# Cross-attention on one core: where in a slot the turned row maxima stand on TensorE

## What was changed

In the slot t = 4 the turning of the batch's first maxima, with its waits, goes from the slot's end to ahead of the weighing. In the slot t = 0 the turning of the previous batch's second maxima goes from behind the third row scores to between the weighing and those row scores. The other lines of the diff are only moved with them; the order of all else on TensorE, and every other engine's program, stay. After the last batch the order stays as it was.

```diff
                         select(b - 1)
 
-                    if t >= 6:
-                        weigh(b, s, t - 6, first)
-                    elif not first:
-                        weigh(b - 1, 1 - s, t + PAIRS - 6, False)
-                    row_scores(i, s, t, 2, first)
-
-                    if t == 0 and not first:
-                        if b > 1:
-                            pe.wait_ge(out_taken, b - 1)
-                        turn_maxima(b - 1, 1)
-                    if t == 1:
-                        if not first:
-                            pe.wait_ge(mT_ready, 4 * b)
-                        values(s, 0)
-                    if t == 3 and masked and not last:
-                        pe.wait_ge(krest_ready, SB * (b + 1) + 3)
-                        sum_penalties(b + 1)
                     if t == 4:
                         if last:
                             pe.wait_ge(mT_ready, 4 * b - 2)
@@
                         else:
                             pe.wait_ge(krest_ready, SB * (b + 1) + 3)
                         turn_maxima(b, 0)
+                    if t >= 6:
+                        weigh(b, s, t - 6, first)
+                    elif not first:
+                        weigh(b - 1, 1 - s, t + PAIRS - 6, False)
+                    if t == 0 and not first:
+                        if b > 1:
+                            pe.wait_ge(out_taken, b - 1)
+                        turn_maxima(b - 1, 1)
+                    row_scores(i, s, t, 2, first)
+
+                    if t == 1:
+                        if not first:
+                            pe.wait_ge(mT_ready, 4 * b)
+                        values(s, 0)
+                    if t == 3 and masked and not last:
+                        pe.wait_ge(krest_ready, SB * (b + 1) + 3)
+                        sum_penalties(b + 1)
                     if t == 7 and not first:
                         project(b - 1)
```

## The program it belongs to

```python
x = x + tanh(g_xattn[0]) * xattn0(layernorm(x), ctx, ctx, mask)
x = x + tanh(g_ffn[0])   * ffn0(layernorm(x))
x = x + tanh(g_xattn[1]) * xattn1(layernorm(x), ctx, ctx)
x = x + tanh(g_ffn[1])   * ffn1(layernorm(x))

# cross-attention, per batch
q, k, v = split(query @ qw.T + qb), split(key @ kw.T + kb), split(value @ vw.T + vb)
scores = einsum('bhqd,bhkd->bhqk', q * 8 ** -0.5, k)     # masked: -1e9
probs  = softmax(scores, axis=-1)
out    = einsum('bhqk,bhkd->bhqd', probs, v) @ ow.T + ob
```

## Baseline

| | us |
|---|---|
| median of 3 runs (2293.64 to 2294.78) | 2293.9 |
| the profiled execution's own time | 2297.11 |
| its span in the profile | 2295.1 |
| TensorE matmuls busy | 2113.2 (92%) |
| VectorE busy | 1566.4 (68%) |
| ScalarE busy | 1335.3 (58%) |
| GpSimd busy | 827.4 (36%) |

### Its profile

The page is one execution under the profiler, slowest core; times in us unless marked ns, Lnnn a source line. Parts: engine busy times, 40 slices in busy tenths (PEclk is TensorE's granted clock), DMA queues, the critical chain, the costliest instruction groups (busy, mean ns, idle before and its releaser), DMA issues. The chain is left out here.

```text
span 2295.1 us, 76576 instructions
## 1 busy us (share of the span) xinstructions
PE 2113.2 (92%) x30372; PEld 1499.5 (65%) x30374; DVE 1566.4 (68%) x4611; ACT 1335.3 (58%) x2314; POOL 827.4 (36%) x697
## 2 busy tenths in 40 slices
PE   4999999999999999979977779999999999999699
PEld 2577767777777777659864347666667767666455
DVE  3777777777777766647744557777777777777567
ACT  2566666666666666632222247767777777777454
POOL 4555555555555555205520222222223223222100
PEclk7999999999999999989977879999999999999889
DMA  5755555555555555310000155445544554554100
GB/s 149 169 146 143 143 141 143 144 145 144 143 143 140 144 138 140 72 34 1 0 18 0 53 137 146 114 109 123 142 115 109 142 130 109 124 140 104 76 8 11
DMA packets 88404, 248.77 MB, mean 108 GB/s; under 512 B 17680, under 2 KB 20152, under 8 KB 87888
## 3 DMA queue, kind: packets, MB, share of 16 engines
q1 hardware_dynamic: 79504, 198.66, 36.0%
q10 hardware_dynamic: 8640, 46.08, 7.0%
HBM read 90.48 MB, written 0.92 MB: 40 GB/s over the span
## 5 line engine op out<-in xcount | busy, mean ns | idle before, releaser
L843 DVE CUSTOM_DVE_ANT_0 p_scratch<-p_row_ps,p_maskb 128x500 f32<-128x500 f32 x768 | 503.2, 674 | 244.4 <-issue 235.0
L845 DVE TENSOR_REDUCE p_mxp<-p_row_ps 128x1 f32<-128x500 f32 x768 | 496.4, 674 | 186.3 <-PE p_row_ps L565 184.3
L588 PEld LDWEIGHTS p_sT_ps<-p_qpack,p_kpack 128*128 128x128 bf16 (+1 forms) x6144 | 440.5, 100 | 223.8 <-issue 57.6
L565 PE MATMUL p_row_ps<-p_kpack,p_qpack 128*128 128x500 bf16 x1536 | 547.9, 381 | 34.6 <-DVE p_mxp L845 14.4
L588 PE MATMUL p_sT_ps<-p_qpack,p_kpack 128*128 128x112 bf16 (+1 forms) x6144 | 548.0, 213 | 14.5 <-ACT p_qpack L761 10.8
L729 ACT ACTIVATE p_pT<-p_sT_ps 128x896 f32<-128x896 f32 x512 | 468.9, 916 | 65.9 <-PE p_sT_ps L588 58.0
L471 POOL TENSOR_TENSOR p_kpart<-p_krest,p_zero 128x500 bf16<-128x500 f32 x192 | 197.0, 1026 | 643.0 <-DVE p_krest L868 642.8
L604 PE MATMUL p_pv_ps<-p_pT,p_vx 128*32 128x112 f32 (+1 forms) x12288 | 405.9, 263 | 8.4 <-issue 7.4
L604 PEld LDWEIGHTS p_pv_ps<-p_pT,p_vx 128*32 128x32 f32 (+1 forms) x12288 | 285.8, 109 | 50.7 <-issue 8.9
L584 PE MATMUL p_sT_ps<-p_pen,identb 128*128 128x448 bf16 (+2 forms) x1024 | 284.3, 306 | 13.2 <-ACT p_qpack L761 10.6
L731 ACT ACTIVATE p_pT<-p_sT_ps 128x448 f32<-128x448 f32 x512 | 278.1, 543 | 0.0
(11 more groups left out here) (239 smaller groups left out, 2327.6 us busy)
## 6 DMA issues: line engine op xcount, KB each, us to landing
p_kpack<-p_kpart SPq DMA_DIRECT2D x768, 187.5 KB, 6.3
x_ctxT<-in_ctxT ACTq DMA_DIRECT2D x60, 750.0 KB, 7.4
p_maskb<-in_mask SPq DMA_DIRECT2D x64, 328.1 KB
p_maskT<-in_maskT SPq DMA_DIRECT2D x32, 336.0 KB, 7.0
e_w<-in_w SPq DMA_DIRECT2D x2, 2048.0 KB
x_ctxT<-in_ctxT SPq DMA_DIRECT2D x2, 1500.0 KB
p_kpack<-p_ones SPq DMA_DIRECT2D x8, 375.0 KB
p_qstack<-p_kpack SPq DMA_DIRECT2D x24, 112.0 KB, 2.3
```

Source lines behind the costliest of these rows:

```text
L565: pe.matmul(row_ps[:, (SB * t + k) % 2, 0:SW], qpack[:, s, t, :, :].rearrange("x h q -> x (h q)"), kpack[:, s, t, k * SW:(k + 1) * SW], st ...
L588: mm = pe.matmul(sT_ps[0:m, k, c:c + ROWS].rearrange("x (h q) -> x h q", q=T), kpack[:, s, t, j * KC:j * KC + m], qpack[:, s, t, :, 0:T], ...
L843: dve.tensor_tensor_reduce(scratch[:, turn, :], bank, maskb[:, s, k * SW:(k + 1) * SW].bitcast(F32), 1.0, -3.0e38, ALU.add, ALU.max, mxp[: ...
L845: dve.tensor_reduce(mxp[:, t, k:k + 1], bank, AX.X, ALU.max).then_inc(s_taken, 1)
```

## Forecast, written ahead of the run

The prediction took TensorE to set the pace in both cross-attentions. Its terms, 10 + 6 + 6 - 2 = 20 us less, gave 2274 us, with 2266 to 2284 us holding it 8 times in 10.

## On the chip

New time over old: 0.9846, so faster.

The kernel after takes 2258.9 us (median of 6 runs, 2256.23 to 2264.17) against 2294.7 us before on the same chip: 35.8 us less, a ratio of 0.9846 (95% interval 0.9833 to 0.9859). I had forecast 2274 us, 20 us less. The profiled execution took 2256.23 us with a mean granted clock of 0.956, against 0.958 before, no higher, so the gain doesn't come from the clock.

A forecast was written before the change was run, and what follows sets the result against it.

The forecast's parts named there:

- the wait that the forecast named as the main gain: Sixth slot's start, both cross-attentions: TensorE awaits ScalarE's copy, about 0.32 us per batch; sparing 10 us masked, 6 us unmasked.
- the turning's own cost: The change adds no work; in the first slot, turning behind the weighing regains about 0.1 us, 6 us over both layers.
- The wait in the masked layer: Before the sixth slot's key scores, with the mask: the whole wait goes, 32 x 0.32 = 10 us.
- The wait in the unmasked layer: Before the sixth slot's key scores: ScalarE's exponential lets the copy come only 0.19 us earlier, 32 x 0.19 = 6 us.
- The stall before the turning: Where the maxima's split ends just before the weighing: a possible stall of some 0.05 us, 2 us in all.
- The forecast's way to a slower kernel: Late maxima hold TensorE some 0.6 us before each weighing: 38 us lost against 20, about 2312 us; slower's chance 0.03.

## Review

### Why the prediction was wrong

The direction was right, and so was the wait that the forecast named as the main gain; the sizes were off, 20 us forecast against 35.8 measured. The main cause of the measured gain: TensorE, which sets the pace, stands less for ScalarE's copy of the turned maxima. With the maxima of the fifth slot turned early, but between full-width matmuls, where turning them cost TensorE as much as before, the kernel took 2273.0 us against 2296.2, 23 us less. The other 13 us came from the turning itself, which costs TensorE less beside the weighing.

The step that failed first is the price of that wait, at the start of the sixth slot: the forecast put the sparing at 16 us, less 2 us for a stall, so 14 us. The interval of that kernel's median (13.5 to 26.4 us less) can't judge this; the lengths of half batches can (from one split of maxima on VectorE to the next), which repeat to 0.01 us in most of the even batches: 32 x (0.46 + 0.34) = 25.6 us for the early turning alone. The second is the turning's own cost, at nothing in the fifth slot and at 6 us in the first; there half batches give, on top of the early turning, 32 x 0.15 = 4.8 us and 31 x (0.21 + 0.06) = 8.4 us.

Point by point, in distances between starts on TensorE in steady batches, 32 batches to each cross-attention:

- **The wait in the masked layer: 0.32 us forecast, 0.45 measured.** From the placing of the queries to the key scores it was 0.66 us, and is 0.21 with the maxima turned early but apart from the weighing, where nothing is waited for. The forecast took its price from the view of waits, which counts only from the listed end of the placing (0.29 us in the batch shown); but key scores that nothing holds start 0.21 us behind the start of the placing, before its listed end at 0.37. In the full change 0.07 us of waiting came back, since TensorE is there sooner.
- **The wait in the unmasked layer: 0.19 us forecast, a half batch shorter by 0.34 measured.** That ScalarE's exponential bounds the gain was right; the bound was not. The forecast set it at the exponential's listed end, 0.55 us behind its start; the copy now starts 0.42 us behind it, so 0.32 us earlier than before, and takes 0.70 us where it took 0.72. With the turning apart from the weighing or beside it the half batch is 0.34 us shorter: 10.9 us, against the forecast's 6 less 2.
- **The stall before the turning: 0.05 us forecast, 0.10 measured, but free.** The last key scores to the turning is 0.39 us in the unmasked layer, against 0.29 to the weighing before. In the full change TensorE stands for the copy a little later anyway, so the stall costs nothing. The forecast's way to a slower kernel, a stall of 0.6 us, didn't come about.
- **The turning's own cost on TensorE.** The forecast said that the change adds no work, gave the fifth slot nothing on this account, and estimated 0.1 us regained in the first slot, 6 us in all. Measured: the turning's eight small matmuls added 0.29 us between two full-width row scores. Ahead of the weighing they add 0.06 us, behind it 0.09. That is 32 x (0.23 + 0.23) + 31 x (0.20 + 0.20) = 27.1 us on TensorE's line, but only about half of it became time, 4.8 + 8.4 = 13.2 us. In the fifth slot waiting for the copy takes up the rest: all 0.23 us in the unmasked layer, 0.07 in the masked.
- **Where the 0.29 us came from.** With the eight matmuls made four times at the old place, a masked half batch grew by 0.31 us; made four times beside the weighing, the weighing began 0.30 us later, and the half batch that holds the first slot grew by 0.31 us. So a further eight matmuls cost 0.10 us at either place, and they don't run under the weighing for nothing. The other 0.19 us was a fixed price for standing alone between full-width matmuls: row scores to row scores was 0.22 us, row scores to turning 0.31. A change of type is not what costs it: the fp32 projection of keys, full-width too, starts 0.22 us behind a bf16 row score (519.08 to 519.30 us before the change), no later than a second row score would. The weighing (128 x 32 weights, four output strips) is narrow too and had borders with full-width matmuls on both sides already; beside it the turning adds no border.
- **Early alone brings most, but not all.** Turned early but with row scores between it and the weighing, the masked half batch lost 0.46 us in place of 0.61, and TensorE's way from the key scores to the placing of the queries stayed at 1.70 us, 1.69 before: all of the wait went there, and nothing of the borders.
- **Given back in the first slot of the unmasked layer.** The 0.20 us freed there gave a half batch shorter by only 0.06 us (12.94 to 12.88). The profile after shows what TensorE waits for there: the weights of the next projection of keys stand 0.36 us for VectorE's rest of the keys, where they had stood for nothing, and the key scores, whose weights stand for ScalarE's copy, start 0.94 us behind the projection where it was 0.84. Those lines, from TensorE's weight loads in the timeline after:

```profile
1581.54 0.30 PEld L518 LDWEIGHTS p_m_ps<-x_ctxT,x_wk 128*128 128x128 f32 x2 [0.36 <-DVE p_krest L868]
...
1582.25 0.63 PEld L588 LDWEIGHTS p_sT_ps<-p_qpack,p_kpack 128*128 128x128 bf16 x8 [0.41 <-ACT p_qpack L761]
```

The sum by half batches: 25.6 + 4.8 + 8.4 = 38.8 us, against 35.8 us between the medians; the batches at the layers' ends, and some irregular ones in either trace, are not in the sum.

The Trainium skill, TensorEngine Tiling (Array Packing), under Key Properties, says that changing the tiling mode, not just the tile, drains TensorE; its list of modes, under Available Configurations, has 128 x 32 tiles. The trace agrees: a turning with full-width matmuls on both sides paid 0.19 us beyond its own columns, and beside the 128 x 32 weighing none of it. That the price is a drain, and not something else at such a border, no run here shows by itself; the runs show that it goes with the neighbour and not with the number of matmuls.

### What to carry to other kernels

Price a wait by the distance between starts with it and without it, and not by the idle time that a view lists: here listed ends lay up to 0.16 us behind the start of what came next, and the main term of the forecast came out at 14 us in place of 26. When a wait on another engine is shortened, read what that engine is doing in the meantime, again by starts; it bounds what can be gained.

Price a small matmul on a busy TensorE by the distance from the neighbour before to the neighbour behind, less the distance that the two have without it, and not by its own duration. Putting narrow matmuls (few output rows) next to other narrow ones, and keeping full-width ones together, took the cost of 126 short bursts here from 0.29 us each to 0.06 or 0.09 without removing one matmul. Then ask whether TensorE waits for something a little later: where it does, the time it is spared turns into waiting.

### What the runs showed of the hardware that I had not expected

- A burst of eight matmuls of 56 columns cost 0.29 us between full-width bf16 matmuls and 0.06 to 0.09 us beside the weighing, while each further burst of eight cost 0.10 us at both places.
- The view of waits names no engine for that price: it stood as 0.22 us of "issue" before a weight load. Such waits before the turning's loads were 30.2 us in 127 times before the change and 8.4 us in 34 after, and I had read them as half harmless.
- On ScalarE a copy that follows an exponential directly starts 0.42 us behind its start, though the exponential is listed with 0.55 us.
